# Extra units' columns copied to fixed buffers by SyncE, one packed word a turn, left rows turned three turns sooner

**Profile.** One profiled execution on the slowest core, in us unless ns is written; L12 is line 12 of the kernel. 1 busy time (PEld: TensorE's weight loads), 2 busy tenths in 40 slices (PEclk: granted clock), 3 DMA queues, 4 the chain that ended last, 5 costly groups with the idle time before them and its releaser, 6 DMA issues.

```text
span 374.2 us, 9639 instructions
## 1 busy us (share of the span) xinstructions
PE 334.8 (89%) x2568; PEld 300.5 (80%) x2568; DVE 255.6 (68%) x998; ACT 194.5 (52%) x548; POOL 213.9 (57%) x235
## 2 busy tenths in 40 slices
PE   5899799999999999898799999999988899999910
PEld 3568678888888989787689999999877799999800
DVE  5988986989898999665556766566533236666640
ACT  2125366556464646564346777777544456556500
POOL 2011146576767676755564788787677702767780
PEclk9999999999999999999999999999999999999965
DMA  5949985121221111112789999996545546554110
GB/s 146 301 128 314 323 240 187 56 93 56 85 84 60 62 60 62 60 62 74 211 254 287 299 305 301 286 288 173 162 139 168 165 123 153 177 172 127 37 36 7
DMA packets 47366, 59.14 MB, mean 158 GB/s; under 512 B 6042, under 2 KB 35188, under 8 KB 47316
## 3 DMA queue, kind: packets, MB, share of 16 engines
q1 hardware_dynamic: 40532, 41.53, 38.5%
q0 software_dynamic: 6416, 16.88, 12.8%
q10 hardware_dynamic: 368, 0.13, 0.1%
HBM read 36.95 MB, written 21.56 MB: 156 GB/s over the span
## 4 chain that ended last, share of the span: by engine, by line
PE 62%; DVE 14%; issue 8%; POOL 5%; DVEq 4%; ACT 4%; DMA 1%; POOLq 0%; ACTq 0%
PE bank L681 13%; PE bank L657 12%; PE bank L571 7%; PE bank L558 5%; PE bank L572 3%; PE bank L503 3%; PE bank L488 3%; PE bank L504 3%; PE bank L489 3%; PE bank L528 3%; DVEq L349 2%; POOL rstdb L769 2%; POOL out_dram L773 2%; DVE pay L1333 2%; PE bank L515 1%
## 5 line engine op out<-in xcount | busy, mean ns | idle before, releaser
L882 ACT ACTIVATE hid<-bank,wb 128x128 f32<-128x128 f32 x312 | 89.0, 368 | 47.7 <-PE bank L657 44.0
L657 PE MATMUL bank<-x1T,wb 128*128 128x128 f32 (+1 forms) x624 | 83.9, 277 | 4.7 <-issue 4.3
L681 PE MATMUL bank<-w2all,hid 128*128 x624 | 85.2, 279 | 1.9 <-DVE pay L1333 0.8
L753 POOL DMA_INDIRECT slot_rows<-pay,sidx x64 | 67.8, 1059 | 32.1 <-issue 16.2
L657 PEld LDWEIGHTS bank<-x1T,wb 128*128 128x128 f32 x624 | 75.8, 192 | 7.5 <-issue 7.5
L681 PEld LDWEIGHTS bank<-w2all,hid 128*128 128x128 f32 x624 | 75.8, 192 | 5.9 <-issue 5.3
L773 POOL DMA_INDIRECT out_dram<-pay x64 | 63.5, 992 | 19.3 <-issue 13.0
L1327 DVE SCALAR_TENSOR_TENSOR pay<-bank,pay 128x128 f32<-128x128 f32 (+1 forms) x78 | 27.2, 348 | 42.6 <-PE bank L681 41.0
L744 POOL TENSOR_TENSOR rstd<-ve,half 128x4 f32<-128x4 f32 x16 | 17.6, 1098 | 62.3 <-DVE nm L999 62.3
L571 PE MATMUL bank<-s,hsb 128*128 128x128 f32 x256 | 41.1, 283 | 2.9 <-ACT hsb L835 2.3
L1333 DVE SCALAR_TENSOR_TENSOR pay<-bank,pay 128x128 f32<-128x128 f32 (+1 forms) x78 | 26.5, 339 | 19.5 <-issue 14.4
(11 more groups left out here) (200 smaller groups left out, 550.5 us busy)
## 6 DMA issues: line engine op xcount, KB each, us to landing
wb<-pair_weights SPq DMA_DIRECT2D x64, 258.0 KB
pay<-slot_rows SPq DMA_DIRECT2D x37, 136.0 KB
xg<-in_L_attn_u_dram SPq DMA_DIRECT2D x16, 256.0 KB, 4.0
wb<-expert_weights SPq DMA_DIRECT2D x28, 129.0 KB
pair_weights<-wall SPq DMA_DIRECT2D x2, 903.0 KB, 8.7
pair_weights<-wall SPq DMA_DIRECT2D x2, 774.0 KB, 10.4
pair_weights<-wall SPq DMA_DIRECT2D x2, 645.0 KB, 9.0
pair_weights<-wall SPq DMA_DIRECT2D x2, 516.0 KB, 7.8
```

The source lines that it names most:

```text
L657: last = mm(ps_h[v][k][:, b * P:(b + 1) * P], wb[m % DW][:, k, b * P:(b + 1) * P], columns[k], start=True, stop=True)
L681: last = mm(ps_y[v][:, k * P:(k + 1) * P], hid[v][:, k, b, :], w, start=b == 0, stop=b == HB - 1)
L753: pool.indirect_dma_start(rows_d, bass.IndirectOffsetOnAxis(ap=sidx[:, t:t + 1], axis=0), row(t).bitcast(I32), None).then_inc(scattered if ...
L882: last = act.activation(hid[v][:, k, b, :], ps_h[v][k][:, b * P:(b + 1) * P], ACT.Gelu, bias=wb[m % DW][:, k, HID + b:HID + b + 1])
```

**Old kernel.**

| what | value |
|---|---|
| time, median of 3 | 376.62 us |
| profiled execution: time, span | 376.03 us, 374.2 us |
| TensorE busy | 334.8 us (89%) |
| VectorE busy | 255.6 us (68%) |
| GpSimd busy | 213.9 us (57%) |
| ScalarE busy | 194.5 us (52%) |
| DMA, mean rate | 158 GB/s |
| chain that ended last, TensorE's share | 62% |

**Computes.**

```python
top_p, top_i = top_k(softmax(flat @ router_w + router_b), 2)
weights = zeros_like(probs).at[arange(T)[:, None], top_i].add(top_p)
shared = gelu(flat @ sw1 + sb1) @ sw2 + sb2
h1 = gelu(einsum('td,edh->teh', flat, rw1) + rb1)
expert_out = einsum('teh,ehd->ted', h1, rw2) + rb2
x = layernorm(flat + shared + einsum('ted,te->td', expert_out, weights))
```

**Change tried.**

- SyncE copies the two blocks of columns of each extra turn from `x1T` to one of 8 fixed buffers (in `xg`, which the first half has finished with), four turns after it fetched that turn's weights in its list (`CLAG = 4`). Per extra turn it now loads four words and issues four transfers in place of two and two.
- TensorE reads these buffers at fixed addresses, and loads one word a turn that holds both experts. VectorE also loads one word for both places.
- `TURN` goes from 10 to 7: left block `j` is turned beside the row of turn `7 + j`. GpSimd's gathers are listed two turns sooner in its program.

```diff
@@ -54,11 +54,13 @@
 
 EARLY, FULL = surely_full(FIRST * PT * P), surely_full(T)
 MID, REST = FULL - EARLY, NT - FULL
-TURN = FULL - REST
+TURN = FULL - REST - 3
 NX = NB
 NXB = NX // 2
 MB = NT + NXB
+CLAG = 4
 ROW = 272
+XBITS = (REST * ROW).bit_length()
 X_AT, S_AT, P_AT, I_AT, G_AT = 0, P, 2 * P, 2 * P + 2, 2 * P + 4
 WROW = HID + HB
 M9 = E + 1
@@ -91,7 +93,7 @@
 
 NORM = norm_turns()
 ROOT = [turn_of(sum(b) - 1) + 2 for b in BATCHES]
-GATHER = [3 + 4 * j // 5 for j in range(REST)]
+GATHER = [1 + 4 * j // 5 for j in range(REST)]
 
 
 def put_turns():
...
@@ -345,8 +350,9 @@
 
             return pay[:, n, S_AT:S_AT + P]
 
-        def word(eng, n):
-            return eng.value_load(btab[0:1, n:n + 1], min_val=0, max_val=(ROWS - BLK) * E * E + E * E - 1)
+        def word(eng, m):
+
+            return eng.value_load(btab[0:1, m:m + 1], min_val=0, max_val=(ROWS - BLK) * E * E + E * E - 1)
 
         def extra_word(eng, m, k):
 
@@ -359,6 +365,10 @@
         def extra_expert(eng, w):
             return eng.snap(w & (E - 1), min_val=0, max_val=E - 1)
 
+        def left_at(n):
+
+            return FULL + n - TURN if TURN <= n < TURN + REST else None
+
         def extras(m):
 
             return FULL <= m < FULL + NXB
@@ -369,7 +379,14 @@
 
         def wb_landed(m):
 
-            return 16 * sum(2 if extras(i) else 1 for i in range(m % DW, m + 1, DW))
+            return 16 * sum(4 if extras(i) else 1 for i in range(m % DW, m + 1, DW))
+
+        def extra_columns(m):
+
+            half_of = m % 2 * 2
+            return xg[m % DW // 2][:, half_of:half_of + 2, :]
+
+        x1T_slots = x1T[:, :].rearrange("p (s d) -> p s d", d=P)
 
         @block.sync
         def _(sp):
@@ -430,6 +447,11 @@
                     sp.dma_start(wb[m % DW][:, k, :], experts_d[bass.ds(expert, 1)]
                                  .rearrange("o p c -> (o p) c")).then_inc(wb_in[m % DW], 16)
 
+            def fetch_columns(m):
+                for k in range(2):
+                    at = extra_slot(sp, extra_word(sp, m, k))
+                    sp.dma_start(extra_columns(m)[:, k:k + 1, :], x1T_slots[:, bass.ds(at, 1), :]).then_inc(wb_in[m % DW], 16)
+
             def fetch_rows(n, at):
                 sp.dma_start(row(n).bitcast(I32), rows_d[bass.ds(at >> 6, BLK), :]).then_inc(xs_in[n % DW], 16)
 
@@ -444,14 +466,19 @@
                     sp.wait_ge(scattered_last, (NT - FIRST * PT) * 16)
                 if m == FULL:
                     sp.wait_ge(table, 3)
+                    sp.wait_ge(skip_sb, NG - FRONT)
+                if m == FULL + CLAG:
+                    sp.wait_ge(xt_sb, TURN + REST)
                 if extras(m):
                     fetch_extras(m)
-                    continue
-                at = word(sp, slot(m))
-                if m >= 4:
-                    fetch_weights(m, at)
-                if m < FULL:
-                    fetch_rows(m, at)
+                else:
+                    at = word(sp, m)
+                    if m >= 4:
+                        fetch_weights(m, at)
+                    if m < FULL:
+                        fetch_rows(m, at)
+                if extras(m - CLAG):
+                    fetch_columns(m - CLAG)
             sp.wait_ge(y_out, NT * 16)
 
         @block.tensor
@@ -642,9 +669,9 @@
                 pe.wait_ge(xs_in[n % DW], n // DW * 16 + 16)
                 reused(pe, xt_sb, n - 1)
                 last = pe.transpose(ps_t[n % 2][:, 0:P], row(n)[:, X_AT:X_AT + P], ident)
-                if n >= TURN:
+                if left_at(n) is not None:
                     pe.wait_ge(tail_in[n - TURN], 16)
-                    last = pe.transpose(ps_t[n % 2][:, P:2 * P], row(n + REST)[:, X_AT:X_AT + P], ident)
+                    last = pe.transpose(ps_t[n % 2][:, P:2 * P], row(left_at(n))[:, X_AT:X_AT + P], ident)
                 last.then_inc(xsT_ps, 1)
 
             def first_layer(m, columns):
@@ -681,35 +708,20 @@
                         last = mm(ps_y[v][:, k * P:(k + 1) * P], hid[v][:, k, b, :], w, start=b == 0, stop=b == HB - 1)
                 last.then_inc(y_ps, 1)
 
-            def columns_of(at):
-                return x1T[:, :].rearrange("p (s d) -> p s d", d=P)[:, bass.ds(at, 1), :].rearrange("p o d -> p (o d)")
-
-            experts, columns = {}, {}
-
-            def look_up(m, k):
-
-                if extras(m):
-                    w = extra_word(pe, m, k)
-                    columns.setdefault(m, []).append(columns_of(extra_slot(pe, w)))
-                    experts.setdefault(m, []).append(extra_expert(pe, w))
+            experts = {}
 
             turn(0)
             for m in range(MB):
                 if m + 1 < FULL:
                     turn(m + 1)
-                if extras(m):
-                    first_layer(m, columns.pop(m))
-                else:
-                    n = slot(m)
-                    first_layer(m, [x1T[:, n * P:(n + 1) * P]] * 2)
-                    at = word(pe, n)
-                    experts[m] = [pe.snap(a & (E - 1), min_val=0, max_val=E - 1) for a in (at >> 3, at)]
-                if m + 1 == FULL:
+                n = slot(m)
+                first_layer(m, [extra_columns(m)[:, k, :] if extras(m) else x1T_slots[:, n, :] for k in range(2)])
+                if m == FULL:
                     pe.wait_ge(table, 3)
-                look_up(m + 1, 0)
+                at = word(pe, m)
+                experts[m] = [pe.snap(a & (E - 1), min_val=0, max_val=E - 1) for a in (at >> 3, at)]
                 if m:
                     second_layer(m - 1, experts.pop(m - 1))
-                look_up(m + 1, 1)
             second_layer(MB - 1, experts.pop(MB - 1))
 
         @block.gpsimd
@@ -866,11 +878,10 @@
 
             def columns(n):
                 act.wait_ge(xsT_ps, n + 1)
-                slots_of = x1T[:, :].rearrange("p (s d) -> p s d", d=P)
-                if n < TURN:
-                    act.copy(slots_of[:, n, :], ps_t[n % 2][:, 0:P]).then_inc(xt_sb, 1)
+                if left_at(n) is None:
+                    act.copy(x1T_slots[:, n, :], ps_t[n % 2][:, 0:P]).then_inc(xt_sb, 1)
                 else:
-                    act.copy(slots_of[:, n:n + REST + 1:REST, :],
+                    act.copy(x1T_slots[:, n:left_at(n) + 1:left_at(n) - n, :],
                              ps_t[n % 2][:, 0:2 * P].rearrange("p (s d) -> p s d", d=P)).then_inc(xt_sb, 1)
 
             def hidden(m):
...
@@ -1234,10 +1245,18 @@
 
                 tlink(dve.tensor_copy(xtab[:, :], more[0:1, 0:NX]))
                 yield
+                dve.tensor_scalar(xexpert[:, :], xtab[:, :], E - 1, None, ALU.bitwise_and)
                 tlink(dve.tensor_scalar(xslot[:, :], xtab[:, :], E.bit_length() - 1, None, ALU.logical_shift_right))
                 yield
-                dve.scalar_tensor_tensor(out=xplace[:, :], in0=xslot[:, :], scalar=float(ROW - E), in1=xtab[:, :],
-                                         op0=ALU.mult, op1=ALU.add).then_inc(table, 1)
+                by_turn = [a[:, :].rearrange("o (m k) -> o m k", k=2) for a in (xexpert, xplace)]
+                dve.scalar_tensor_tensor(out=btab[:, FULL:FULL + NXB], in0=by_turn[0][:, :, 0], scalar=float(E),
+                                         in1=by_turn[0][:, :, 1], op0=ALU.mult, op1=ALU.add)
+                tlink(dve.scalar_tensor_tensor(out=xplace[:, :], in0=xslot[:, :], scalar=float(ROW - E), in1=xtab[:, :],
+                                               op0=ALU.mult, op1=ALU.add))
+                yield
+                tlink(dve.tensor_scalar(xshift[:, :], by_turn[1][:, :, 0], XBITS, None, ALU.logical_shift_left))
+                yield
+                TT(xboth[:, :], xshift[:, :], by_turn[1][:, :, 1], ALU.bitwise_or).then_inc(table, 1)
                 yield
 
             pair = [iter(())]
@@ -1291,18 +1310,26 @@
 
             ready = {}
 
+            def in_left(at):
+                return nc.s_assert_within(at, 0, REST * ROW, skip_runtime_bounds_check_because=
+                                          "the word is made of two places that lie in the left rows")
+
             def look_up(m, k):
 
                 n = slot(m)
-                if extras(m):
-                    x = 2 * (m - FULL) + k
-                    at = dve.value_load(xplace[0:1, x:x + 1], min_val=0, max_val=REST * ROW)
-                    rows_at = dve.snap(at & (8191 ^ (E - 1)), min_val=0, max_val=REST * ROW)
-                    ready[m, k] = flat[:, S_AT:][:, bass.ds(rows_at, P)], flat[:, G_AT:][:, bass.ds(at, 1)]
+                if extras(m) and k == 0:
+                    x = m - FULL
+                    both = dve.value_load(xboth[0:1, x:x + 1], min_val=0, max_val=(REST * ROW << XBITS) + REST * ROW)
+                    for u, at in enumerate((both >> XBITS, both & ((1 << XBITS) - 1))):
+                        at = in_left(dve.snap(at))
+                        rows_at = in_left(dve.snap(at & ((1 << XBITS) - E)))
```

(12 more changed lines are left out.)

**Forecast.** TensorE bounded the kernel before; with the copies SyncE's list would pace the extra turns. 376.6 + 28 = 405 us, the stall delaying SyncE's start and TensorE's 10 us gain hidden; 8 times in 10 between 394 and 414.

**After the run.** The kernel now needs 8.9% more time.

The changed kernel takes 409.99 us (median of 4 runs, 409.88 to 410.99) against 376.63 us before (median of 4): a ratio of 1.0893, 95% interval 1.0874 to 1.0911. The profiled execution has a span of 408.2 us against 374.2.

The account below looks back on a forecast made before the run.

Parts of the forecast that it names:

- SyncE's 1.17 us an item is its own work, not a wait: SyncE's 28 extra weight fetches: 1.17 us each is load, register work and issue back to back; a copy costs the same.
- The rival: SyncE's 1.17 us set by something else: copies keep up, extra turns 1.9 us, kernel 371 us; faster by over 0.2% given 0.07.
- 60 items at 1.17 us, 70 us: SyncE's list for turns 37 to 54: 8, 40 and 12 items, 70 us, so turn 50's first layer comes 28 us later.
- A stall of 4.5 us at turn 7: Left block 0 needed at turn 7's transposes; its gather starts only at 204.9, so TensorE stalls some 4.5 us.
- TensorE's gain, 10 us, is hidden under SyncE's pace: TensorE's 14 extra turns: one word and fixed addresses save 14 x 0.75 = 10 us, which SyncE's pace hides.
- The left turns behind it "run as before": Left turns after turn 50 keep their old pace, their weights in time.
- The sum: Whole kernel: 376.6 us plus 28 us for turn 50's later first layer gives 405 us.

**Why the prediction was right, and where its numbers were off.**

**Main cause.** The kernel became 33.4 us slower (376.6 to 410.0), and 28 us of this come from SyncE's list: with the left blocks turned as before and the copies kept, the kernel still took 404.2 us, although TensorE's look-ups had become cheaper by some 12 us (below). SyncE runs its program one instruction after the other. It was given 28 copies, each with a look-up, in a stretch in which it already worked almost without a pause: its weight fetches for the 14 extra turns (turns 37 to 50, two looked-up experts each) had filled 32.8 us, 2.34 us a turn, with 0.5 us of waiting, while TensorE took 2.65 us a turn. With two copies more a turn SyncE took 5.06 us in the first ten and 3.65 in the last four, and TensorE's extra turns came 4.62 us apart and waited 27.6 us for copies. With the copies alone taken out (and TensorE reading columns at fixed places) the kernel took 371.3 us, against 410.0 with them. The other 5.8 us of the loss come from turning the left blocks earlier (below).

**"SyncE's 1.17 us an item is its own work, not a wait": right.** The prediction read the 1.17 us of each weight fetch as load, register work and issue, and gave a copy the same price. This step carried the forecast. With the same 28 copies issued from fixed places, so that only SyncE's look-ups were missing, the kernel took 392.5 us: the bytes were the same and 17.5 us were gone. In that run SyncE still worked back to back, 3.5 us a turn. The rival, that something else set the 1.17 us, so that the copies would keep up and the kernel would take 371 us, fell.

**"60 items at 1.17 us, 70 us": too small.** The items are the 28 weight fetches, the 28 copies and the 4 fetches of left weights that stand between the last pairs of copies. From SyncE's first load at 260.4 us to the end of its last issue at 334.8 (333.07 + 1.72) it took 74.4 us, 1.24 us an item. The price was taken from weight fetches, whose issue takes 0.34 us; the issue of a copy from one place in SBUF to another took 0.50 us, and the two copies of one pair 1.37 and 1.26 us in all. The Trainium skill (DMA: Bandwidth & Descriptors, Issuing engines are not separate DMA queues) says that issuing from several engines only saves the sequencer's time to initiate a DMA, which "is usually small relative to the DMA itself"; here it was not: the issue of a copy alone held SyncE for 0.50 us, and the copy with its look-up for 1.37 us, beside 1.86 us from the start of the issue to landing.

**"A stall of 4.5 us at turn 7": right in kind, too small in cost.** The change needs left block 0 at turn 7 instead of 10. TensorE waited 4.7 us there for the first gather of left rows. Its place two turns sooner in GpSimd's program did not bring it forward: GpSimd itself waited 5.4 us for the last scattered rows to land, and the gather started at 206.1 us, against 204.9 before. But TensorE then ran on at the lower of its two clock levels, 1.2 GHz. The table by stretches (start:end us; length; busy time of TensorE, its weight loads, VectorE, ScalarE, GpSimd; granted clock; DMA share; GB/s) shows it:

```profile
core 0: us, PE busy (x) PEld busy (x) DVE busy (x) ACT busy (x) POOL busy (x), PEclk, DMA share, GB/s
205.00:210.20 5.20, 0.65 (x6) 0.41 (x5) 2.01 (x8) 0.11 (x1) 3.19 (x4) 0.99 0.78 223
210.20:211.00 0.80, 0.68 (x3) 0.68 (x4) 0.00 (x0) 0.17 (x1) 0.71 (x1) 0.50 0.62 174
211.00:212.00 1.00, 1.00 (x7) 1.00 (x6) 0.00 (x0) 0.46 (x2) 0.79 (x1) 0.50 0.37 91
212.00:213.00 1.00, 1.00 (x7) 1.00 (x6) 0.00 (x0) 0.83 (x4) 0.97 (x2) 0.50 0.35 91
213.00:214.00 1.00, 1.00 (x9) 1.00 (x9) 0.03 (x1) 0.17 (x1) 0.81 (x2) 0.75 0.30 96
214.00:216.00 2.00, 2.00 (x21) 2.00 (x20) 1.03 (x5) 1.52 (x5) 1.40 (x2) 1.00 0.82 231
```

Eight matmuls that took 0.89 us took 1.71 and the next eight 1.43, which is 1.4 us more. Turn 7 began 7.1 us later than before (214.15 against 207.03), and SyncE's extra fetches, which follow TensorE's turns, 7.2 us later (261.18 against 253.94). By runs, the earlier turning costs 5.8 us with the copies (410.0 against 404.2) and 6.9 us without them (371.3 against 364.5); with the copies it saves SyncE a wait of 1.4 us for the last left block.

**"TensorE's gain, 10 us, is hidden under SyncE's pace": right.** With the copies and the earlier turning both taken out, one word a turn and fixed addresses gave 376.6 - 364.5 = 12.2 us: extra turns of 1.82 us on average in place of 2.65. The prediction had put them at 1.9. In the changed kernel TensorE spent what it saved in waiting for copies.

**The left turns behind it "run as before": right.** The prediction let the 27 left turns, 51 to 77, follow at their old pace. From the first layer of turn 50 to the end it is 72.0 us, before 72.1.

**The sum.** 405 us were forecast. The first layer of turn 50 was put at 330.5 us and came at 336.2. SyncE began 2.9 us later than forecast (260.4 against 257.5), since the stall cost more than its wait; its list took some 4 us longer; and the last copy landed 1.4 us after its issue ended, where 2.5 had been assumed. So the mechanism held and two terms were too small, one of them partly made up for by the third.

**What to carry to other kernels.**

An engine that only issues transfers shows no busy time, but its program has a length: add up load, register work and issue for each item, and compare that with the time of a turn before giving it more. If it already works back to back, a look-up taken off another engine and put there lengthens it by its full time: 28 of them were worth 17.5 us here. Data that is wanted sooner must also exist sooner: look at what the transfer that brings it waits for, not at its place in a program.

**What the runs showed of the hardware.**

- A copy from SBUF to SBUF of 64 KB held SyncE for 0.50 us at an address from a register (485 to 597 ns) and for 0.57 us at a fixed address (470 to 718 ns); a 129 KB fetch of weights from DRAM held it for 0.34 us. A fixed address saved the look-up and none of the issue. In one pair of copies from fixed addresses the first issue took 0.47 us and the second, right behind it, 0.59.
- After TensorE had waited 4.7 us, it was at work from 210.3 us on; its granted clock was 0.50 from 210.2 to 213, 0.75 from 213 to 214, and 1.00 from 214 on.
- Extra turns were 2.65 us apart with two looked-up words in TensorE and columns at addresses from registers, and 1.82 us with one word and fixed addresses, for as many matmuls of the same shape. VectorE's words went from two to one in the same step, and the three were not tried apart.
